# Scan passes: gate's products, input copy, layer-norm statistics and roots, and step bias are moved

**Profiler page.** How to read it: one execution, slowest core, us unless ns; L and a number is a source line. 1 busy time by engine, 2 the same in 40 slices (tenths; PEclk the granted TensorE clock), 3 DMA queues, 4 the chain that set the end, 5 groups by cost and what they waited for, 6 DMA issues and landing times. The chain is left out here.

```text
span 622.5 us, 6839 instructions; the slowest of 8 cores (615.9 to 622.5 us)
## 1 busy us (share of the span) xinstructions
PE 378.6 (61%) x1568; PEld 217.9 (35%) x1568; DVE 479.2 (77%) x1227; ACT 307.9 (49%) x695; POOL 275.2 (44%) x165
## 2 busy tenths in 40 slices
PE   7398895895945177796867677687876430000323
PEld 3165553474434043444434343444432220000111
DVE  5589895496670978979787988989799669998555
ACT  1488783241235577586857668586855230000012
POOL 3304500700320487777959587796969200001000
PEclk9589798697987599898887989888887865555555
DMA  4684000000000808054250706135270000000000
GB/s 107 176 277 121 3 2 2 0 1 1 1 1 9 263 3 245 26 128 146 71 201 3 260 10 219 54 90 182 33 240 1 1 6 6 9 7 7 0 1 9
DMA packets 24588, 45.42 MB, mean 73 GB/s; under 512 B 8042, under 2 KB 14307, under 8 KB 24419
## 3 DMA queue, kind: packets, MB, share of 16 engines
q1 hardware_dynamic: 22723, 43.84, 23.4%
q10 hardware_dynamic: 1824, 1.14, 0.9%
HBM read 42.49 MB, written 0.39 MB: 69 GB/s over the span
## 5 line engine op out<-in xcount | busy, mean ns | idle before, releaser
L1647 POOL TENSOR_TENSOR m_read<-m_state,m_c_rep 128x1024 f32<-128x1024 f32 x62 | 144.6, 2352 | 23.6 <-DMA m_c_rep<-m_rows 8.5
L1536 PE MATMUL bank<-m_read,ident 128*128 128x512 f32 x256 | 131.9, 668 | 24.2 <-POOL m_read L1647 24.1
L1568 ACT ACTIVATE bank<-bank,w_a 128x256 f32<-128x256 f32 (+1 forms) x256 | 101.6, 453 | 25.1 <-DVE m_state L1617 17.3
L1590 POOL TENSOR_TENSOR m_inp<-m_u_kept,m_b_rep 128x1024 f32<-128x1024 f32 x32 | 75.2, 2348 | 60.9 <-DMA m_b_rep<-m_rows 28.8
L1617 DVE TENSOR_TENSOR_SCAN m_state<-bank,m_state,m_inp 128x256 f32<-128x256 f32 x128 | 84.9, 729 | 10.2 <-ACT bank L1568 9.3
L1608 DVE TENSOR_TENSOR_SCAN m_state<-bank,m_inp 128x512 f32<-128x512 f32 x64 | 74.5, 1207 | 16.8 <-ACT bank L1568 16.5
L1536 PEld LDWEIGHTS bank<-m_read,ident 128*128 128x128 f32 x256 | 54.2, 218 | 87.7 <-issue 57.3
L568 ACT ACTIVATE s_prob<-bank,s_shift 128x512 f32<-128x512 f32 x64 | 43.9, 688 | 12.6 <-DVE s_shift L490 9.9
L483 DVE TENSOR_REDUCE s_top<-bank 128x1 f32<-128x512 f32 x64 | 43.8, 685 | 4.0 <-PE bank L431 4.0
L2247 PE MATMUL bank<-db_follow,db_below 77*77 77x512 f16 x2 | 1.3, 634 | 72.1 <-DVE db_follow L2190 70.0
L1590 DVE TENSOR_TENSOR m_inp<-bank,m_b_rep 128x1024 f32<-128x1024 f32 x32 | 38.1, 1211 | 5.3 <-ACT m_u_kept L1554 5.3
(11 more groups left out here) (438 smaller groups left out, 779.5 us busy)
## 6 DMA issues: line engine op xcount, KB each, us to landing
m_b_rep<-m_rows SPq DMA_DIRECT2D x32, 512.0 KB, 7.8
m_c_rep<-m_rows SPq DMA_DIRECT2D x32, 512.0 KB, 11.0
w_taps<-in_mb_conv SPq DMA_DIRECT2D x1, 2048.0 KB
w_in_w<-in_mb_in SPq DMA_DIRECT2D x1, 1024.0 KB
s_k<-kparts SPq DMA_DIRECT2D x6, 128.0 KB, 2.5
w_out_w<-in_mb_out SPq DMA_DIRECT2D x1, 512.0 KB
s_q<-qparts SPq DMA_DIRECT2D x3, 128.0 KB, 2.3
s_q<-qparts ACTq DMA_DIRECT2D x3, 128.0 KB, 3.6
```

The lines of the kernel that those rows point to most:

```text
L1536: done = pe.matmul(self.chip.bank[:, SUM, :], self.chip.ident[:], m.read[:, q % READS, n % PAIR].rearrange("p c t -> p (c t)"), start=(n = ...
L1568: last = a.activation(self.half(DECAY + at % DECAYS, c)[:, first:], step_of(m, k)[:, c, first:], ACT.Exp, scale=m.w.a[:, k // CHUNKS, c, n ...
L1590: return eng.tensor_tensor(lanes(m.inp[:, q % INPUTS]), u.unsqueeze(1).broadcast_to([P, PAIR, NCH, CH]), over_channels(m.b_rep, p), ALU.mult)
L1647: return eng.tensor_tensor(m.read[:, q % READS], lanes(m.state[:, p]), over_channels(m.c_rep, p), ALU.mult)
```

**Timings so far.**

- median of 3 runs: 624.82 us (623.62 to 625.93)
- profiled execution, its own time: 624.34 us
- its span on the slowest core: 622.5 us (615.9 to 622.5 us over the cores)
- VectorE busy: 479.2 us (77%)
- TensorE busy: 378.6 us (61%)
- ScalarE busy: 307.9 us (49%)
- GpSimd busy: 275.2 us (44%)
- granted TensorE clock, mean: 0.786 to 0.799 over the cores
- copy of the scan input (L1554) of two passes in a row: starts at 312.85 and 349.81 us

**Reference program.**

```python
hs = _layer_norm(residual, norm_w[i], norm_b[i])
xz = jnp.einsum('bld,ed->ble', h, in_w)
x, z = jnp.split(xz, 2, axis=-1)
...                                    # conv over 4 positions, per channel
x = jax.nn.silu((xT + cb[None, :, None]).transpose(0, 2, 1))
x_dbl = jnp.einsum('bld,ed->ble', x, xp_w)
dt = jax.nn.softplus(jnp.einsum('blr,dr->bld', x_dbl[..., :DT_RANK], dtp_w) + dtp_b)
...                                    # Bc, Cc: the next 16 and 16 columns of x_dbl
hstate = dA * hstate + (dt_i * x_i)[..., None] * B_i[:, None, :]     # dA = exp(dt * A)
y = jnp.einsum('bdn,bn->bd', hstate, C_i)
...
y = ys.transpose(1, 0, 2) + Dp * x
y = y * jax.nn.silu(z)
return jnp.einsum('ble,de->bld', y, out_w)
```

**Modification.**

- The gate's products go to the bank that holds the scan input of the running scan (and takes the next step sizes later), instead of WIDE. They wait for the copy and for VectorE's last product from that bank, no longer for the convolution's SiLU. The product of pair 6 moves ahead of scan 6.
- ScalarE's copy of the scan input comes after decays 0 and 1, and VectorE's first product no longer waits for it; the copy waits for that product.
- The norm's statistics come after scan 2 instead of before it, and the root's operations after scan 3. The rough root and a second copy of the refined one lie in PSUM (the WIDE bank), which costs one operation more.
- The step bias is a 65th row of the step weights against a row of ones, so the magnitude and the ReLU are one activation each over both channel halves, without bias.

```diff
 SCALAR_ORDER = (
-    ("keep", 0), ("decay", 0), ("decay", 1), ("decay", 2), ("decay", 3), ("decay", 4), ("add", 0), ("root", 0),
+    ("decay", 0), ("decay", 1), ("keep", 0), ("decay", 2), ("decay", 3), ("decay", 4), ("add", 0), ("root", 0),
     ("decay", 5), ("norm", 0), ("turn", 0), ("decay", 6), ("decay", 7), ("decay", 8), ("decay", 9), ("decay", 10),
...
 VECTOR_ORDER = (
-    ("input", 0), ("scan", 0), ("scan", 1), ("join", 0), ("input", 1), ("input", 3), ("stats", 0), ("scan", 2),
-    ("root", 0), ("norm", 0), ("scan", 3), ("scan", 4), ("scan", 5), ("scan", 6), ("scan", 7), ("input", 6),
-    ("scan", 8), ("scan", 9), ("scan", 10), ("scan", 11), ("scan", 12), ("scan", 13), ("scan", 14), ("scan", 15),
+    ("input", 0), ("scan", 0), ("scan", 1), ("join", 0), ("input", 1), ("input", 3), ("scan", 2), ("stats", 0),
+    ("scan", 3), ("root", 0), ("scan", 4), ("scan", 5), ("input", 6), ("scan", 6), ("scan", 7), ("scan", 8), ("scan", 9), ("scan", 10), ("scan", 11), ("scan", 12), ("scan", 13), ("scan", 14), ("scan", 15),
     ("soft", 0), ("soft", 1), ("soft", 2), ("soft", 3), ("u", 0))
...
         self.chip, self.m = chip, m
-        names = ("stats", "moments", "log", "rough", "newton", "shift", "normed", "turned", "h", "conv", "gate", "x_silu",
+        names = ("one", "stats", "moments", "log", "rough", "newton", "rooted", "shift", "normed", "turned", "h", "conv", "gate", "x_silu",
                  "z_silu", "ranked", "rank_out", "bc_out", "dt_raw", "dt_out", "abs", "over", "small", "squared", "under", "big", "logged", "soft", "dt", "u")
...
         self.tmp, self.log, self.rstd, self.shift = (sb(n, [P, CT]) for n in ("tmp", "log", "rstd", "shift"))
+        self.rough, self.rooted = (chip.bank[:, WIDE, n * CT:(n + 1) * CT] for n in range(2))
...
             def _(g):
+                g.memset(self.m.rank[DR:DR + 1, :], 1.0).then_inc(self.f["one"], 1)
                 for core, front, ended in self.stages():
...
             a.wait_ge(self.f["u"], k + 1)
+            a.wait_ge(s["input_v"], k * len(VECTOR_MADE) + 1)
             if k >= 2:
...
         if what == "input":
-            v.wait_ge(s["kept"], k + 1)
+            if n == VECTOR_MADE[0]:
+                v.wait_ge(self.f["u"], k + 1)
+            else:
+                v.wait_ge(s["kept"], k + 1)
             self.make_input(v, k, n, u_of(m, k)).then_inc(s["input_v"], 1)
...
         if what == "gate":
-            pe.wait_ge(f["x_silu"], NCH * (k + 1))
+            pe.wait_ge(f["h"], k + 1)
+            if k >= 1:
+                pe.wait_ge(self.s["kept"], k)
+                pe.wait_ge(self.s["input_v"], k * len(VECTOR_MADE))
             for c in range(NCH):
-                last = pe.matmul(self.half(WIDE, c), m.w.in_w[:, layer, DI + c * P:DI + (c + 1) * P],
+                last = pe.matmul(step_of(m, k)[:, c], m.w.in_w[:, layer, DI + c * P:DI + (c + 1) * P],
                                  m.h_t[:, PAD + at:PAD + at + CH], start=True, stop=True)
...
             pe.wait_ge(f["rank_out"], k + 1)
-            pe.wait_ge(f["z_silu"], k + 1)
+            if k == 0:
+                pe.wait_ge(f["one"], 1)
             for c in range(NCH):
-                pe.matmul(self.half(WIDE, c), m.w.dtp_w[:, layer, c * P:(c + 1) * P], m.rank[:], start=True, stop=True)\
-                    .then_inc(f["dt_raw"], 1)
+                last = pe.matmul(self.half(WIDE, c), m.w.dtp_w[:, layer, c * P:(c + 1) * P], m.rank[:],
+                                 start=True, stop=True)
+            last.then_inc(f["dt_raw"], 1)
...
             a.wait_ge(f["moments"], CT * (k + 1))
+            if k >= 1:
+                a.wait_ge(f["dt"], k)
             a.activation(self.log[:], self.moments[:, :, 1], ACT.Ln, bias=m.w.eps[:]).then_inc(f["log"], 1)
             a.wait_ge(f["log"], k + 1)
-            a.activation(self.rstd[:], self.log[:], ACT.Exp, scale=-0.5).then_inc(f["rough"], 1)
+            a.activation(self.rough, self.log[:], ACT.Exp, scale=-0.5).then_inc(f["rough"], 1)
         if what == "norm":
-            a.wait_ge(f["shift"], k + 1)
+            a.wait_ge(f["shift"], 2 * (k + 1))
             if k >= 1:
...
                 a.wait_ge(self.s["gated"], k - CHUNKS + 1)
-            a.activation(m.zs[:, :, cols], self.chip.bank[:, WIDE, :].rearrange("p (c t) -> p c t", c=NCH),
-                         ACT.Silu).then_inc(f["z_silu"], 1)
+            a.activation(m.zs[:, :, cols], step_of(m, k), ACT.Silu).then_inc(f["z_silu"], 1)
         if what == "rank":
             a.wait_ge(f["ranked"], k + 1)
-            a.activation(m.rank[:], self.half(NARROW, 0)[0:DR], ACT.Copy).then_inc(f["rank_out"], 1)
+            a.activation(m.rank[0:DR], self.half(NARROW, 0)[0:DR], ACT.Copy).then_inc(f["rank_out"], 1)
             if k >= 1:
...
             a.activation(m.bc[:], self.half(NARROW, 0)[DR:DR + 2 * DS], ACT.Copy).then_inc(f["bc_out"], 1)
-        bias = lambda c: col[:, 2 + NCH + c:3 + NCH + c]
         if what == "mag":
-            a.wait_ge(f["dt_raw"], NCH * (k + 1))
-            for c in range(NCH):
-                a.activation(m.mag[:, c], self.half(WIDE, c), ACT.Abs, bias=bias(c)).then_inc(f["abs"], 1)
+            a.wait_ge(f["dt_raw"], k + 1)
+            a.activation(m.mag[:], m.small, ACT.Abs).then_inc(f["abs"], 1)
         if what == "relu":
-            a.wait_ge(f["dt_raw"], NCH * (k + 1))
-            for c in range(NCH):
-                a.activation(m.relu[:, c], self.half(WIDE, c), ACT.Relu, bias=bias(c)).then_inc(f["dt_out"], 1)
+            a.wait_ge(f["dt_raw"], k + 1)
+            a.activation(m.relu[:], m.small, ACT.Relu).then_inc(f["dt_out"], 1)
         if what == "over":
-            a.wait_ge(f["abs"], NCH * (k + 1))
+            a.wait_ge(f["abs"], k + 1)
             a.activation(m.over[:], m.mag[:], ACT.Relu, bias=m.w.neg_least[:]).then_inc(f["over"], 1)
...
             a.wait_ge(f["over"], k + 1)
-            a.wait_ge(f["dt_out"], NCH * (k + 1))
+            a.wait_ge(f["dt_out"], k + 1)
             a.activation(m.small, m.over[:], ACT.Exp, scale=-1.0, bias=m.w.neg_least[:]).then_inc(f["small"], 1)
...
-            a.wait_ge(f["abs"], NCH * (k + 1))
+            a.wait_ge(f["abs"], k + 1)
             if k >= 1:
...
             self.root(v, k)
-        if what == "norm":
-
-            v.wait_ge(f["newton"], 3 * (k + 1))
-            if k >= 1:
-                v.wait_ge(f["normed"], k)
-            v.scalar_tensor_tensor(self.shift[:], self.moments[:, :, 0], -1.0, self.rstd[:], ALU.mult, ALU.mult)\
-                .then_inc(f["shift"], 1)
         if what == "soft":
...
-        f, tmp, rstd = self.f, self.tmp, self.rstd
+        f, tmp, rough = self.f, self.tmp, self.rough
         v.wait_ge(f["rough"], k + 1)
-        chain = Chain(v, f["newton"], at=k * 3)
-        chain.do(v.scalar_tensor_tensor(tmp[:], self.moments[:, :, 1], LN_EPS, rstd[:], ALU.add, ALU.mult))
-        chain.do(v.scalar_tensor_tensor(tmp[:], tmp[:], -0.5, rstd[:], ALU.mult, ALU.mult))
-        chain.do(v.scalar_tensor_tensor(rstd[:], tmp[:], 1.5, rstd[:], ALU.add, ALU.mult))
+        chain = Chain(v, f["newton"], at=k * 2)
+        chain.do(v.scalar_tensor_tensor(tmp[:], self.moments[:, :, 1], LN_EPS, rough, ALU.add, ALU.mult))
+        chain.do(v.scalar_tensor_tensor(tmp[:], tmp[:], -0.5, rough, ALU.mult, ALU.mult))
+        v.scalar_tensor_tensor(self.rooted, tmp[:], 1.5, rough, ALU.add, ALU.mult).then_inc(f["rooted"], 1)
+        if k >= 1:
+            v.wait_ge(f["normed"], k)
+        v.scalar_tensor_tensor(self.rstd[:], tmp[:], 1.5, rough, ALU.add, ALU.mult).then_inc(f["shift"], 1)
+        v.wait_ge(f["rooted"], k + 1)
+        v.scalar_tensor_tensor(self.shift[:], self.moments[:, :, 0], -1.0, self.rooted, ALU.mult, ALU.mult)\
+            .then_inc(f["shift"], 1)
...
             v.wait_ge(f["logged"], k + 1)
-            if k >= 1:
-                v.wait_ge(self.s["kept"], k)
+            v.wait_ge(f["z_silu"], k + 1)
             v.scalar_tensor_tensor(step_of(m, k), big, m.w.log_small[:], e, ALU.subtract, ALU.add).then_inc(f["dt"], 1)
```

More of the change, by code:

```diff
@@ L1131, in __init__ @@
         self.in_w, self.taps = sb("in_w", [D, NL, 2 * DI]), sb("taps", [D, NL, DC, DI])
-        self.xp_w, self.dtp_w = sb("xp_w", [P, NL, NCH, DR + 2 * DS]), sb("dtp_w", [DR, NL, DI])
-        self.col = sb("col", [P, NL, 2 + 3 * NCH])
+        self.xp_w, self.dtp_w = sb("xp_w", [P, NL, NCH, DR + 2 * DS]), sb("dtp_w", [DR + 1, NL, DI])
+        self.col = sb("col", [P, NL, 2 + 2 * NCH])
         self.a = sb("a", [P, NL, NCH, DS])
@@ L1280, in pool @@
                 g.tensor_scalar(self.direct[:, layer, c], self.chip.ident[:],
-                                self.col[:, layer, 2 + 2 * NCH + c:3 + 2 * NCH + c], None, ALU.mult).then_inc(self.made, 1)
+                                self.col[:, layer, 2 + NCH + c:3 + NCH + c], None, ALU.mult).then_inc(self.made, 1)
         chain = Chain(g, self.mean_ws)
@@ L1337, in __init__ @@
```

(6 more changed lines are left out.)

**Effect.** New time over old: 0.9755, so faster.

The changed kernel takes 610.18 us (median of 4 runs, 609.98 to 611.0). Against the kernel before on the same chip, 625.03 us, the ratio is 0.9755 (95% interval 0.9713 to 0.9796): 15 us faster. The forecast was 606 us, in a range of 600 to 614.

A forecast was written before the change was run, and what follows sets the result against it. Each scan pass was taken as one chain between VectorE and ScalarE. Savings of 2.3 us over eight passes, 18 us, plus 2 us for the roots made 20 us less, 605 us, stated as 606, range 600 to 614.

The forecast's parts named there:

- The copy, 0.7 us a pass: Start of each scan pass: VectorE's first product no longer waits for ScalarE's copy of the scan input, saving 0.7 us.
- The statistics, 0.8 us a pass: Norm statistics placed one scan later: that scan covers VectorE's wait for ScalarE's sum, saving 0.8 us a pass.
- The gate, 1.0 of 2.2 us a pass: ScalarE's 2.2 us wait before the gate's SiLU ends; the 1.2 us product moved ahead delays decay 10, leaving about 1.0.
- The bias, 0.3 us a pass: Step bias in the matmul: four ScalarE activations of 0.43 us become two of about 0.7, saving 0.3 us a pass.
- The roots, 2 us in all: VectorE's root operations, an operand in PSUM: no hits behind GpSimd products, about 4 us in all, counted half, 2 us.
- The strongest way to be slower: GpSimd, starting 1.6 us later, paces the scans and roots collide each pass at 2 us: 630 us; slower had chance 0.02.
- 2.3 us over eight passes is 18 us: Scan passes: terms of 2.6 us a pass, less 0.3 for the tail's next wait, counted over eight passes as 18 us.
- the next wait in the tail takes perhaps 0.3: End of each pass: of the 2.6 us the terms save together, the tail's next wait takes back perhaps 0.3.

**Why the prediction was right, and which step missed.**

The forecast was 606 us, in a range of 600 to 614, and 0.95 for faster; the kernel takes 610.18 us against 625.03, a ratio of 0.9755 (0.9713 to 0.9796).

**What made it faster.** VectorE waits less in each scan pass. Seven passes, from one scan input to the next, fell from 247.2 to 232.3 us (mean of eight cores), and VectorE's waits in them from 35.3 to 21.9: 4.7 us for ScalarE's copy of the scan input and 4.5 us for ScalarE's sum are gone, 4.2 us went from the waits for decays, and the root operations take 1.3 us less. Undone one at a time in the new kernel, the gate's move costs 7.9 us of these passes (619.83 us), the statistics and the root one scan earlier 5.5 us (616.23 us), the copy ahead of the first product 4.2 us and the bias out of the matmul 3.3 us. That is 20.9 us against the 14.9 that all gained together, because one part needs the others: without the gate's move the other parts gained 7.0 us, the gate's move on top of them 7.9, and put alone on the kernel before it gained nothing in the passes (1.4 us longer).

**The copy, 0.7 us a pass: held.** The wait of 5.3 us over eight products is gone (1.5 us of idle time is left, 0.2 of it for DMA), and undoing it costs 4.2 / 7 = 0.6 us a pass.

**The statistics, 0.8 us a pass: size held, reason incomplete.** The wait for the sum, 4.5 us over seven passes in the mean of the cores, is gone. Undoing the move costs 5.5 / 7 = 0.8 us a pass, but only 2.2 us of the 5.5 are that wait. The rest comes another way: an earlier front leaves TensorE a longer gap before the rank's products, ScalarE's wait for the step product rises from 1.5 to 4.0 us a core, and VectorE's waits before the last two scans rise by 2.2 us.

**The gate, 1.0 of 2.2 us a pass: the size held, but not on its own, and by a path that is only part of the forecast's.** The forecast said that the product moved ahead of scan 6 takes back 1.2 us, and undoing the part costs 7.9 / 7 = 1.1 us. Of that, VectorE's wait before scan 11 has 0.8 us (3.1 against 2.2 a pass) and a wait before scan 6 has 0.6, which the moved product fills once the copy and the statistics no longer hold VectorE up ahead of it; the forecast didn't have that one. The 2.2 us were read from one pass, too; in the mean ScalarE waited 1.6 us a pass for the gate's products.

The forecast took the terms as independent. Put alone on the kernel before, the gate's move gave a ratio of only 0.9949 (626.96 us), and seven passes of 248.6 us, 1.4 more than before. ScalarE then reached the magnitude 0.6 us sooner in each pass, but TensorE's step product ended 0.5 us later. TensorE had idled up to 4.3 us between the gate's and the rank's products, and the sums ahead of the step product took 2.9 us instead of 2.3, at a lower granted clock (0.63 against 0.84 on the two cores whose clock over the passes was near that of the kernel before). ScalarE waited 6.2 us a core for the step product, against 0.8 before, and the 3.2 us that VectorE saved before scan 11 came back as 3.8 us before scans 14 and 15. Two smaller things changed in that run too: the wait for the sum was 2.8 us shorter, and the roots, still in SBUF, took 1.3 us more. In the changed kernel statistics and root come later, the gap is 1.3 to 3.0 us in every such pass but one, the rank's products were slow in 8 of 64 cases, and ScalarE's wait is 1.5 us. Of the idle engine's granted clock the Trainium skill, page "TensorE: Matmul & The Clock Gate", section "HAM oscillation — how this bites in real kernels", says that a gap in TensorE's work can throttle what follows it; the trace agrees, with 0.50 granted behind a gap of 4.1 us against 1.00 behind 2.3. That the clock is the cause here is read from the traces; no run changed the gap alone.

**The bias, 0.3 us a pass: a little small.** Undoing it costs 3.3 / 7 = 0.47 us. The joined activations took 0.61 and 0.63 us, not the forecast's 0.7, and the two save 3.8 us of ScalarE's time over eight passes.

**The roots, 2 us in all: about right, by luck.** The forecast read them on the slowest core, took 4 us and halved it for what the scans might hide. The means it read, 529 and 460 ns over seven operations each, make 4.9 us there, from three held operations, not two. The other cores had one to three (14 on eight cores), 2.3 us a core over the seven passes, and the operation that was added takes 1.0 of it back. In the changed kernel no root operation took over 0.17 us, as forecast.

**The strongest way to be slower: its mechanism is real.** The forecast named it so: roots put where GpSimd's next product begins collide in every pass, and the kernel ends at 630 us. With nothing but the roots' tiles put back into SBUF the kernel took 640.28 us, slower than before (1.0196, 1.0115 to 1.0278). Two operations in a pass lasted 2.24 and 2.26 us beside a GpSimd product of 2.34. The operand in PSUM is what keeps this out, so the new order only pays with it. The Trainium skill, page "SBUF — State Buffer", section "Who interferes with whom", has the rule: "A DVE instruction with two SBUF inputs contends with a GpSimd instruction that reads SBUF". The trace agrees: of the 320 root operations of the changed kernel, with one input in PSUM, 190 began while a GpSimd product was running, and none took over 0.17 us. The other half of that way to be slower, a GpSimd that starts 1.6 us later and then paces the scans, did not come: with the copy first again the passes were longer, not shorter.

**The step that missed: "2.3 us over eight passes is 18 us".** With the roots it made 20 us, 605 us of what became 610, and both of its factors were too large. The number of passes: only seven stages run a scan and a front together. The front ahead of them gained 0.7 us (the first scan input starts at 203.8 us before and 203.1 after, mean of cores). The last pass has no front, so only the copy's term can show in it, and it lost 0.6 us: from its scan input to the join it took 32.8 us before and 33.4 after (mean of cores). On two cores it gained just the copy's 0.6 us (32.0 us). On the other six it took 33.4 to 34.5 us, as VectorE waited 4.2 to 4.5 us for the last sums instead of 2.8; before, one core did. TensorE's last twelve sums in the changed kernel, core 7 and then core 3:

```profile
465.50 7.11 PE L1537 MATMUL bank<-m_read,ident 128*128 128x512 f32 x12 [2.62 <-POOL m_read L1652]
```

```profile
457.13 5.42 PE L1537 MATMUL bank<-m_read,ident 128*128 128x512 f32 x12 [2.63 <-POOL m_read L1652]
```

The granted clock was 0.76 on core 7 and 1.00 on core 3. The gain of a pass: the seven gained 14.9 us, 2.1 each with the roots in it, where the forecast's terms make 2.3 and 0.3 for the roots. What was mis-sized is the overlap, "the next wait in the tail takes perhaps 0.3": every single term came out at about its size or above when undone, 3.0 us a pass together, and all of them gained 2.1. So 3 us are missing in the seven passes and 2.5 in the eighth. Together 14.9 + 0.7 - 0.6 = 15.0 us, the difference of the mean spans (619.3 to 604.3), near the 14.3 of the longest spans and the 14.9 of the medians.

Of the seven, the first scan pass and the third gained least, 1.5 us each. In the first (35.1 to 33.6 us) four cores took 34.5 to 35.1 us and the others 31.9 to 32.7: GpSimd's first read waits for C's rows (2.9 us on the slowest core), TensorE's sums stand ahead of the turn, and the front comes late. That is read from the traces of eight cores and wasn't tried by itself.

**What to carry to other kernels.**

A term that is right in a chain can be worth nothing alone: work taken off one engine's wait can leave another engine idle long enough to slow what follows, so test a part both by undoing it in the new kernel and by making it alone in the old. When tiny VectorE operations are moved, look which GpSimd product starts there, and put one operand into PSUM before moving them. And count a saving only for the stages that have the wait: first and last passes of a pipeline are other passes. Read a wait on all cores and in all passes before pricing it, since one pass of the slowest core had 2.2 us where the mean had 1.6.

**What the runs showed of the hardware.**

- A VectorE operation of 128x2 with all its inputs in SBUF that stood behind the start of a GpSimd product of 2.34 us on SBUF tiles lasted until that product ended, up to 2.32 us and mostly 2.24 to 2.27, and 0.13 to 0.17 us where nothing held it. It was held twice in a row by two GpSimd products: the second began 2.30 us after the first, while a VectorE operation of 0.15 us stood between the two held ones. With one input in PSUM, none of 190 operations that began beside a running product took over 0.17 us.
- The same gap of TensorE need not end in the same clock: behind 2.62 us (core 7) and 2.63 us (core 3) before the last sums, one core was granted 0.76 over the next 7 us and the other 1.00.
